# Adding the causal mask on VectorE instead of TensorE in a pre-norm attention and mixture-of-experts layer

**Trace summary.** How to read it: one execution, slowest core, us unless ns; L and a number is a source line. 1 busy time by engine, 2 the same in 40 slices (tenths; PEclk the granted TensorE clock), 3 DMA queues, 4 the chain that set the end, 5 groups by cost and what they waited for, 6 DMA issues and landing times.

```text
span 1405.0 us, 28535 instructions
## 1 busy us (share of the span) xinstructions
PE 1328.9 (95%) x8578; PEld 1171.3 (83%) x8578; DVE 905.6 (64%) x1875; ACT 722.3 (51%) x1688; POOL 571.1 (41%) x587
## 2 busy tenths in 40 slices
PE   5999999999999899999999999999889997989998
PEld 4888888888888787888778888888779887978886
DVE  5667666666667878687886666666776632345536
ACT  2655555555555555554445555555455553545443
POOL 5535535355232223213043635441003664546554
PEclk9999999999999999999999999999999998999999
DMA  3253544525533000000001201020459996899963
GB/s 118 83 173 105 188 164 133 172 97 183 164 135 102 19 20 16 16 16 20 12 31 60 66 27 68 34 86 0 151 202 311 368 337 237 307 363 378 302 200 116
DMA packets 128246, 195.98 MB, mean 139 GB/s; under 512 B 10400, under 2 KB 99744, under 8 KB 128160
## 3 DMA queue, kind: packets, MB, share of 16 engines
q1 hardware_dynamic: 64752, 110.04, 23.4%
q10 hardware_dynamic: 51120, 51.26, 10.9%
q0 software_dynamic: 12288, 33.57, 6.8%
HBM read 107.79 MB, written 87.03 MB: 139 GB/s over the span
## 4 chain that ended last, share of the span: by engine, by line
PE 82%; DVE 7%; issue 3%; ACT 3%; DMA 3%; another core or an unknown queue 1%; SPq 1%; ACTq 0%; POOL 0%; POOLq 0%; DVEq 0%
PE ps_s L782 9%; PE ps_t L841 8%; PE ps_s L784 8%; PE ps_s L783 8%; PE ps_x L782 6%; PE ps_x L783 6%; PE ps_x L784 6%; PE ps_z L782 5%; PE ps_z L784 5%; PE ps_z L783 5%; PE ps_t L1006 3%; PE ps_z L1006 3%; PE ps_s L975 2%; PE ps_t L782 2%; PE ps_t L783 2%
## 5 line engine op out<-in xcount | busy, mean ns | idle before, releaser
L1116 ACT ACTIVATE prob<-ps_s,neg_max 128x128 f32<-128x128 f32 (+7 forms) x256 | 189.4, 741 | 256.3 <-DVE neg_max L1312 252.1
L1327 DVE TENSOR_TENSOR pT_lo<-ps_t,pT_hi 128x512 fp32r<-128x512 f32 (+2 forms) x320 | 189.4, 603 | 104.9 <-ACT pT_hi L1132 101.3
L1132 ACT ACTIVATE pT_hi<-ps_t 128x512 fp32r<-128x512 f32 (+2 forms) x320 | 161.4, 533 | 94.8 <-PE ps_t L841 92.1
L1312 DVE TENSOR_REDUCE neg_max<-ps_s 128x1 f32<-128x128 f32 (+7 forms) x256 | 186.8, 748 | 14.0 <-PE ps_s L784 11.5
L679 POOL DMA_INDIRECT xs<-xn,slots x128 | 127.7, 997 | 134.8 <-PE ps_z L1006 67.6
L841 PE MATMUL ps_t<-ident,prob 128*128 128x128 f32 x1152 | 170.8, 274 | 9.4 <-ACT prob L1116 4.2
L841 PEld LDWEIGHTS ps_t<-ident,prob 128*128 128x128 f32 x1152 | 136.7, 140 | 33.1 <-DVE pT_lo L1327 5.7
L782 PE MATMUL ps_s<-k_hi,q_hi 128*128 128x512 f32 (+2 forms) x384 | 154.7, 403 | 0.0
L1524 DVE TENSOR_TENSOR h<-sg,ps_s 128x256 f32<-128x256 f32 x112 | 46.9, 418 | 155.9 <-ACT sg L1166 103.9
L782 PE MATMUL ps_s<-ring,a_hi 128*128 x384 | 125.5, 327 | 14.3 <-SPq L530 11.9
L784 PE MATMUL ps_s<-k_hi,q_lo 128*128 128x512 f32 (+2 forms) x384 | 133.7, 348 | 0.0
(11 more groups left out here) (306 smaller groups left out, 3682.9 us busy)
## 6 DMA issues: line engine op xcount, KB each, us to landing
ring<-ws SPq DMA_DIRECT2D x56, 512.0 KB
xs<-taken SPq DMA_DIRECT2D x16, 1536.0 KB, 9.8
xq<-xs ACTq DMA_DIRECT2D x48, 512.0 KB
xs<-yq ACTq DMA_DIRECT2D x48, 512.0 KB
ws<-split_to SPq DMA_DIRECT2D x34, 512.0 KB, 3.1
raw<-experts_dram SPq DMA_DIRECT2D x34, 256.0 KB, 3.4
raw_a<-w_a_dram SPq DMA_DIRECT2D x15, 512.0 KB, 4.4
ring_down<-experts_dram SPq DMA_DIRECT2D x56, 128.0 KB
```

What stands on the lines that cost most here:

```text
L1116: act.activation(prob[c][:, j, 0:width(r)], ps_s[r % 2][:, 0:width(r)], ACT.Exp, bias=neg_max[:, r:r + 1], accum_out=row_sum[:, c, j:j + 1 ...
L1132: act.activation(to, ps_t[m % 2][:, j * P:], ACT.Copy).then_inc(s_hi, 1)
L1312: dve.tensor_reduce(neg_max[:, r:r + 1], ps_s[r % 2][:, 0:width(r)], AX.X, ALU.max, negate=True).then_inc(s_max, 1)
L1327: dve.tensor_tensor(lo, ps_t[m % 2][:, j * P:], hi.bitcast(F32), ALU.subtract).then_inc(s_bank_free, 1)
```

**Timings so far.**

| What | Value |
|---|---|
| Time, median of 3 runs | 1381.85 us (1377.54, 1381.85, 1383.18) |
| Profiled execution | span 1405.0 us; its own device time stands in no list |
| TensorE matmuls | 1328.9 us busy, 95% |
| TensorE weight loads | 1171.3 us, 83% |
| VectorE | 905.6 us, 64% |
| ScalarE | 722.3 us, 51% |
| GpSimd | 571.1 us, 41% |
| The chain that ended last | PE 82%, DVE 7%, issue 3%, ACT 3%, DMA 3% |

**Reference program.**

```python
B, S, D, H, Dh = 2, 1024, 256, 16, 128
x = x + attn(layernorm(x))          # causal, 16 heads of width 128
x = x + ffn(layernorm(x))           # router over 32 experts, best 8 of them, and a shared expert

k, q, v = (einsum("ihd,bpd->biph", W, x) for W in (W_K, W_Q, W_V))
scores = einsum("biph,biqh->biqp", k, q)
mask = tril(ones((S, S)))
masked = scores * mask - 1e10 * (1.0 - mask)
attn = softmax(masked / sqrt(Dh), axis=-1)
z = einsum("biqp,biph->biqh", attn, v)
out = einsum("df,bqf->bqd", W_O, z_flat)
```

**Change tried.** The identity-times-mask matmul and the bf16 identity are removed. VectorE does one operation with two inputs for each row block: it adds a mask (widened to 1024 columns, of which the last 128 hold the triangle), multiplies by -1, writes the result as fp32 from PSUM into the SBUF tile of the exponentials, and takes the row's minimum, which is the negated maximum. ScalarE reads that SBUF tile with scale -1 and writes the exponentials over it. TensorE now waits for VectorE's operation, not ScalarE's, before it writes the PSUM tile again. Two small tiles move into space used by others.

```diff
@@ constants
-    ident, ident_bf = sb("ident", [P, P]), sb("ident_bf", [P, P], BF16)
-    causal = sb("causal", [P, P], BF16)
+    ident = sb("ident", [P, P])
+    causal = sb("causal", [P, S], BF16)
...
-        pool.affine_select(out=causal[:, :], in_=causal[:, :], compare_op=ALU.is_ge, fill=MASKED,
+        pool.affine_select(out=causal[:, S - P:], in_=causal[:, S - P:], compare_op=ALU.is_ge, fill=MASKED,
                            base=0, pattern=[[-1, P]], channel_multiplier=1).then_inc(s_const, 1)
@@ TensorE
         def scores(a, r, row, x_need):
-            pe.wait_ge(s_exp, row + EXP0 - 1)
+            pe.wait_ge(s_max, row + MAX0 - 1)
             pe.wait_ge(s_x_free, x_need + X0)
             q = slice(r * P, (r + 1) * P)
             to = ps_s[r % 2]
-            pe.matmul(to[:, r * P:(r + 1) * P], ident_bf[:, :], causal[:, :], start=True, stop=False,
-                      skip_group_check=True)
             for k0 in range(0, width(r), NQ):
                 k1 = max(min(width(r), k0 + NQ), k0 + 2 * P)
-                diagonal = k0 <= r * P < k1
                 last = three(to[:, k0:k1], q_hi[a][:, q], q_lo[a][:, q], k_hi[a][:, k0:k1],
-                             k_lo[a][:, k0:k1], not diagonal, True, diagonal)
+                             k_lo[a][:, k0:k1], True, True)
             last.then_inc(s_scores, 1)
@@ ScalarE
         def exponentials(r, row):
-            act.wait_ge(s_max, row + 1)
+            act.wait_ge(s_max, row + MAX0 + 1)
             c, j = r // BC, r % BC
-            act.activation(prob[c][:, j, 0:width(r)], ps_s[r % 2][:, 0:width(r)], ACT.Exp,
-                           bias=neg_max[:, r:r + 1],
+            act.activation(prob[c][:, j, 0:width(r)], prob[c][:, j, 0:width(r)], ACT.Exp,
+                           bias=neg_max[:, r:r + 1], scale=-1.0,
                            accum_out=row_sum[:, c, j:j + 1]).then_inc(s_exp, 1)
@@ VectorE
         def maximum(r, row):
             dve.wait_ge(s_scores, row + 1)
-            dve.tensor_reduce(neg_max[:, r:r + 1], ps_s[r % 2][:, 0:width(r)], AX.X, ALU.max,
-                              negate=True).then_inc(s_max, 1)
+            dve.sem_inc(s_seen_row, 1)
+            c, j = r // BC, r % BC
+            dve.tensor_tensor_reduce(out=prob[c][:, j, 0:width(r)], in0=ps_s[r % 2][:, 0:width(r)],
+                                     in1=causal[:, S - width(r):], scale=-1.0, scalar=-NEVER,
+                                     op0=ALU.add, op1=ALU.min,
+                                     accum_out=neg_max[:, r:r + 1]).then_inc(s_max, 1)
```

More of the change, by code:

```diff
@@ L303, in build @@
     xT_lo = sb("xT_lo", [P, ND, B * S], F32R)
-    ident, ident_bf = sb("ident", [P, P]), sb("ident_bf", [P, P], BF16)
-    causal = sb("causal", [P, P], BF16)
-    zero, neg_half = sb("zero", [P, 1]), sb("neg_half", [P, 1])
+    ident = sb("ident", [P, P])
+    causal = sb("causal", [P, S], BF16)
+    halves = sb("halves", [P, 2])
+    zero, neg_half = halves[:, 0:1], halves[:, 1:2]
     xn = sb("xn", [P, NT, D])
@@ L322, in build @@
     pair_a, pair_b, group = sb("pair_a", [P, NT, G]), sb("pair_b", [P, NT, G]), sb("group", [P, NT, G])
-    rank, kept = sb("rank", [P, NT, G]), sb("kept", [P, NT, G])
+    rank, kept = pair_a, sb("kept", [P, NT, G])
     best, taken = sb("best", [P, NT, 8]), sb("taken", [P, NT, E])
     total, inv_total = sb("total", [P, NT]), sb("inv_total", [P, NT])
-    coeff = sb("coeff", [P, NT, E])
     below, thr = sb("below", [P, E, E], BF16), sb("thr", [P, NT])
@@ L396, in build @@
     expT, counts = [expT_b0[:, :], expT_b1], [counts_b0[:, :], counts_b1]
+    coeffs = [r[2][:, NT * E:2 * NT * E].rearrange("p (t e) -> p t e", e=E) for r in rooms]
     thr_int = slots[0][:, 0, 0:NT]
@@ L423, in build @@
     s_pool = sem("pool_hi")
-    s_scores, s_max, s_exp = sem("scores"), sem("max"), sem("exp")
+    s_scores, s_seen_row, s_max, s_exp = sem("scores"), sem("seen_row"), sem("max"), sem("exp")
     s_bank, s_hi, s_bank_free = sem("bank"), sem("pT_hi"), sem("bank_free")
@@ L444, in build @@
     s_out = [sem(f"out{b}") for b in range(B)]
-    EXP0, BANK0, PV0, X0, O0 = 2, 2, 3, 1, 1
+    MAX0, BANK0, PV0, X0, O0 = 2, 2, 3, 1, 1
     WS0, YS0 = 16, 16
-    CONSTS = 25 + WORD
+    MASKS = 6
+    CONSTS = 23 + WORD
     X_SCORES = [X0 + x_before + count_of(order, ("M", b, 0)) + 1
@@ L578, in _ @@
         pool.memset(zero[:, :], 0.0).then_inc(s_const, 1)
-        pool.memset(ident_bf[:, :], 0.0).then_inc(s_const, 1)
         pool.memset(causal[:, :], 0.0).then_inc(s_const, 1)
[L581 to L584, removed]
-        pool.affine_select(out=causal[:, :], in_=causal[:, :], compare_op=ALU.is_ge, fill=MASKED,
+        pool.wait_ge(s_const, 4)
+        pool.affine_select(out=ident[:, :], in_=ident[:, :], compare_op=ALU.not_equal, fill=1.0,
+                           base=0, pattern=[[-1, P]], channel_multiplier=1).then_inc(s_const, 1)
+        pool.affine_select(out=causal[:, S - P:], in_=causal[:, S - P:], compare_op=ALU.is_ge, fill=MASKED,
                            base=0, pattern=[[-1, P]], channel_multiplier=1).then_inc(s_const, 1)
@@ L646, in _ @@
         pool.iota(thr_int, pattern=[[P, NT]], base=0, channel_multiplier=0).then_inc(s_const, 1)
-        pool.wait_ge(s_const, 18 + 1 + WORD)
+        pool.wait_ge(s_const, 16 + 1 + WORD)
         pool.tensor_copy(number[:, :], number_int).then_inc(s_const, 1)
@@ L777, in _, with three @@
         pe.sem_inc(s_pv, PV0)
[L778 to L784, removed]
+        pe.wait_ge(s_const, MASKS)
+        def three(to, w_hi, w_lo, m_hi, m_lo, start, stop):
+            pe.matmul(to, w_hi, m_hi, start=start, stop=False)
+            pe.matmul(to, w_hi, m_lo, start=False, stop=False)
+            return pe.matmul(to, w_lo, m_hi, start=False, stop=stop)
         def transpose_xn(q, d, bank):
@@ L838, in transpose @@
             pe.wait_ge(s_bank_free, use + BANK0 - 1)
-            pe.wait_ge(s_exp, rows + EXP0)
+            pe.wait_ge(s_exp, rows)
             for j in range(max(n - c * BC, 0), BC):
@@ L935, in gate_up @@
             if g < 2:
-                pe.wait_ge(s_exp, NP * ROWS + EXP0 - 1 + g)
+                pe.wait_ge(s_max, NP * ROWS + MAX0 - 1 + g)
             if what == "s":
@@ L1090, in _ @@
         act.dma_start(raw_o[:, 0, :], w_o[0]).then_inc(s_raw_o[0], 16)
-        act.sem_inc(s_exp, EXP0)
         def xn_high(half, d, bank, use):
@@ L1245, in _ @@
         dve.sem_inc(s_bank_free, BANK0)
+        dve.sem_inc(s_max, MAX0)
         dve.sem_inc(s_x_free, X0)
@@ L1428, in route @@
                 ready()
-                step(dve.tensor_tensor(coeff[:, :, :], taken[:, :, :],
+                step(dve.tensor_tensor(coeffs[b][:, :, :], taken[:, :, :],
                                        inv_total[:, :].unsqueeze(2).to_broadcast([P, NT, E]), ALU.mult))
@@ L1479, in dispatch @@
                 elif stage % 3 == 2:
-                    step(dve.tensor_tensor(part, same, coeff[:, t, :].unsqueeze(2).to_broadcast(shape),
+                    step(dve.tensor_tensor(part, same, coeffs[b][:, t, :].unsqueeze(2).to_broadcast(shape),
                                            ALU.mult))
@@ L1557, in _ @@
             elif kind == "R":
+                if n == 0:
+                    dve.wait_ge(s_const, MASKS)
                 maximum(n, n)
```

**Predicted.** The prediction took TensorE to bound the kernel in attention: 1382 us less 29 for the removed mask matmuls, plus 8 for new waits behind VectorE, gives 1361 us, with 1345 to 1385 us as the range.

**Outcome.** Run time went down by 1.3%.

The changed kernel took 1361.41 us (median of 4 runs, 1360.20 to 1363.25); the kernel before, on the same chip, 1380.59 us. The ratio is 0.9873, 95% interval 0.9851 to 0.9895: 1.3% faster, 17.5 us by the ratio and 19.2 us by the medians.

The account below looks back on a forecast made before the run.

Parts of the forecast that it names:

- main cause: TensorE in attention: removing the 256 mask matmuls takes 26 to 33 us off its stream.
- the second term: VectorE in attention: a possible separate accumulator read delays splits behind row blocks, giving 6 to 10 us of new TensorE waits.
- TensorE bounds attention: In four stretches of attention TensorE is busy 191 to 200 of each 200 us, so time cut there comes off nearly whole.
- the stream's term: TensorE's stream in attention: each of 256 masks costs 0.10 to 0.13 us, 26 to 33 us together.
- My correction in it: Of about 0.13 us per mask, some 0.03 us may be the switch to scores after other work and stay.
- the 49 us of my bound: VectorE: a separate accumulator read, bounded by ScalarE's 0.193 us, adds at most 256 x 0.193 = 49 us.
- the earlier release of the PSUM tiles helps little: PSUM tiles in attention come free earlier, which helps little because they are not waited for now.
- The way to a slower kernel: VectorE's operation at half rate: 190 us more makes it attention's bound, about 1420 us; chance of slower by over 0.5%, 0.11.

**Why the prediction was right.**

I predicted 1361 us, within 1345 to 1385, as 26 to 33 us off TensorE's stream less 6 to 10 us of new waits because VectorE works longer. The kernel took 1361.41 us, 0.9873 of before (0.9851 to 0.9895). Total and main cause were right; the reason for the second term was not, and that its size came out near is luck.

The main cause is the time that the mask's 256 bf16 matmuls took from TensorE. Leaving them out of the kernel before, with nothing else changed, gave a ratio of 0.9856 (0.9841 to 0.9871), the whole gain. Putting one per row block back into the changed kernel cost 1.59 points, 21.9 us, and more than undid it (1.0032).

That TensorE bounds attention was right in that an added 256-column matmul of its usual type per row block, 30 us of stream, cost 21.6 us. It was not the whole truth: I had time off its stream come off the end nearly whole, and about three quarters of it did; and a second, small reduction on VectorE for each row block, 47.7 us more of its time, cost 17.8 us.

The size of the stream's term, 0.10 to 0.13 us for each mask, read off the starts of five matmuls, was right: summed over all of attention, the stream lost 28.5 us, 0.11 us each. My correction in it was incomplete and came out even. I took off 0.03 us that would stay because scores may follow other work: that part is real, 0.08 us behind transposes, which precede about 4 row blocks in 10. But there the mask also held up the transposes ahead of it by 0.08 us (four of them took 0.44 us with the mask behind them and 0.36 without), which I had not seen, and this came off.

The second term, about 8 us given back because VectorE's operation gets longer by an accumulator read, is the step that failed. VectorE was busy 677.4 us in attention before and 679.9 after, and with an addition in its place, without minimum and without read, the kernel took the same time (ratio 0.9881, 0.9864 to 0.9898), and the addition itself as long as the full operation (742 ns in the median). Had the 49 us of my bound come about, they would have cost about 18 us by the run with the second reduction, an estimate, and not 6 to 10. What stood in the term's place is this: with the mask left out of the kernel before, 28.3 us were taken off the mask's, the scores' and the transposes' part of TensorE's stream, and attention got only 21.8 us shorter though no other engine had more to do. The 6.5 us between them are 3.2 us more of idle time of TensorE and 3.3 us in matmuls whose work had not changed, mostly waits too short to show as idle. As I read it, TensorE came earlier to results of ScalarE and VectorE that were not ready as much earlier: transposes waited 3.4 us for exponentials instead of 2.1, and output projections 2.6 us instead of 0.9 for a PSUM bank that VectorE's split frees; with the matmul put back into the changed kernel these were 2.5 and 0.9 us. The rest of the change (VectorE's write to SBUF, ScalarE's read of it at 776 ns instead of 741, the earlier release) cost another 4.4 us by the ratio of 1.0032, in attention 1.6 to 3.3 us. That this is ScalarE's slower read is plausible and not shown: with ScalarE reading PSUM again, and TensorE waiting for ScalarE before it writes a PSUM tile again, the ratio was 0.9862 (0.9840 to 0.9883); with that wait alone it was 0.9878, within the intervals. In all some 10 us of the stream's 28.5 came back in attention, not for the reason that I gave.

That the earlier release of the PSUM tiles helps little was right: with TensorE waiting for ScalarE again before it writes a tile, the ratio was 0.9878 (0.9858 to 0.9897), not to be told from the changed kernel.

The way to a slower kernel, an operation at half rate, did not occur: 742 ns in the median, like the reduction before it. Its price of about 1420 us was not backed by the rows it came from either: 190 us more over some 960 us are 40 in each 200, which lifts VectorE from 133 to 155 to 173 to 195, still not above TensorE's 191 to 200. No run here tried it.

**What to carry to other kernels.**

Price a small matmul of another type from the starts around it, over some ten instructions on both sides, and not by its slot: here the slot was 0.034 us and the whole 0.11. Before counting on all of a cut in the busiest engine's stream, look how near the other engines are to its pace and expect part of the cut back as waits; here, with VectorE busy 71% of attention, about a quarter came back with nothing else changed (6.5 of 28.3 us). A new order of the work is not to be judged by one engine's losses alone: moving transposes together to save at most 4.4 us cost 30.5 us.

**What the runs showed of the hardware that I had not expected.**

An accumulator read of VectorE (83 ns) ran inside the last 0.07 us of its operation, so that the next instruction came about 0.01 us later, and two single-column memsets behind it added 0.02 us; 512 of them left the time unchanged (ratio 0.9882 against 0.9873). The Trainium skill, on the page "VectorE: DVE Perf Modes", section "Two Vector instructions with no wait between them", counts an operation that writes out its accumulator as two instructions, and says that a held instruction starts only when every earlier one has finished; the trace agrees in that the read, which by that section's rule is not held, started 0.07 us before the operation's end.

The first fp32r matmul behind a bf16 matmul or an fp32 transpose held TensorE 0.08 us longer than one of the same width behind its own type (314 ns instead of 232 for 512 columns, 201 instead of 118 for 256), in over 250 cases behind the mask and 265 behind transposes. The few first matmuls behind a wait show 0.07 to 0.11 us more as well, so that it may be lost overlap with the weight load and not the type as such; no run parts the two. The weight loads of the types, first of the bf16 mask in the second profile of the kernel before, then of the transposes' fp32 and of the scores' fp32r:

```profile
L827 PEld LDWEIGHTS ps_s<-causal,ident_bf x256: 94/96/150, 26.1 to 984.9; 128*128 128x128 bf16 x128
...
L841 PEld LDWEIGHTS ps_t<-ident,prob x1152: 137/140/230, 36.1 to 1001.3; 128*128 128x128 f32 x192
...
L784 PEld LDWEIGHTS ps_s<-k_hi,q_lo x384: 186/188/331, 26.4 to 986.0; 128*128 128x128 f32 x192
```

The Trainium skill, on the page "TensorE: Matmul & The Clock Gate", section "Weight-path perf modes — Fast Weight Load (FWL) and DoubleRow", has a faster weight load for 128 weights of a type other than FP32 and gives it about a factor of two. The 96 ns of bf16 against the 188 ns of fp32r agree with that, against the 140 ns of fp32 the factor is 1.5; whether it is this faster load that makes the difference, no run here shows.
